# Edge chunks of 256 in place of 512, two to a slot, in a graph layer on one core

## The chip, the cores and the metric

The kernel runs on one core of one Trainium2 chip. The metric is the device time of one execution in microseconds. A measurement of this kernel is the median of its executions. A profiled execution gives a trace; its span is the time from the first to the last instruction of the program.

## What is computed

6250 nodes of 256 features, 200,000 edges sorted by their target. One graph layer and one layer of experts follow each other; the part that the change touches is the attention over edges.

```python
proj = (x @ gat_w.T).reshape(n, NH, FOUT)              # 4 heads of 64
e = leaky_relu(s_src[src] + s_tgt[tgt], 0.2)           # a score of each edge and head
exp_e = exp(e - max(e))
denom = segment_sum(exp_e, tgt)
agg = segment_sum(proj[src] * attn[:, :, None], tgt)   # attn = exp_e / denom[tgt]
deg = segment_sum(ones, src)
perm = argsort(deg + deg_noise)                        # order of the nodes for the scan
y = mamba(x[perm], ...)                                # a state space scan along the nodes
```

Behind it stand an output of gates and two matrices, a layer norm, and the experts (top 2 of 8).

## The kernel before

All engines run programs of their own that meet at semaphores; the order of work on each is written out by hand. The stages are: `front` (layer norm, the rows `proj` with the scores of each node, written to a table in HBM), then the edges, which run through three stages beside other work, then `nodes`, `plan` and `experts`.

**Edges.** 49 tiles hold 128 nodes each. The sorted edges are cut into chunks of 512, and a chunk that has edges of two tiles is done once for each: at most 391 + 48 = 439 of them, 440 slots. `tile_of` holds the tile of each slot. A slot gathers its 512 rows from the table (`gather`, line 567: four indirect DMAs by GpSimd, of 128 rows each), brings the targets of its edges relative to the tile (`rows`, line 575, by the SP queue) and makes a matrix of ones from them (`one_hot`, lines 628 and 633, ScalarE). TensorE turns it (`turn`, line 663) and multiplies it with the tile's scores (`spread`, line 670). ScalarE copies both out (`keep_turned`, lines 643 and 644). VectorE makes the weights of four slots at once (`logits`, lines 585 to 602), scales the gathered rows with them (`scale`, line 610). TensorE sums the scaled rows over the edges of a node, in one accumulation of four steps of 128 edges (`gather_sums`, line 683), and VectorE adds the sums to the tile's part of `ACC` (`add`, line 620). The tile's number comes from `tile_of` into a register of the engine's sequencer: by VectorE for `add` (line 615) and by TensorE for `spread` (line 668).

In slot S the engines work at different distances: ScalarE on S+5 and S+4, TensorE turns and spreads S+4 and sums S-2, VectorE adds S-3, makes logits from S on where S is a multiple of four, and scales S-1. GpSimd gathers ahead; a slot's buffer is free when the sums of the slot eight before are done (`free`). The row sums of successive slots alternate between two banks `fl_ps`, and the sums of a slot wait for the addition of the slot two before:

```python
        def edges_tensor(pe, S):
            if not early(S.number, 2):
                gather_sums(pe, S - 2)
            turn(pe, S + GU)
            spread(pe, S + GU)
```

**The stages.** 36 slots run beside the counting of degrees. The next 56 run beside the ranking of the nodes: in 49 of them a tile's 128 keys are compared with the keys of all tiles ahead of it (`compare`, line 866 on VectorE); ScalarE sums the result along the row (`add_up`, line 898) and TensorE along the column (line 921). Tiles with long and with short rows alternate (`tile_at`). 12 slots stand beside the sorting of the rows and the first preparation. The last 336 run in the main loop, 14 bodies of 32 positions with 24 edge slots in them: three positions of four have one. A body does two blocks of 224 nodes, 16 positions each, two positions for two states of the scan. An even position has VectorE's scan (line 1124), an odd one its read-out (line 1134) and the next inflow (line 1111). TensorE copies the rows of B and C for them (lines 1353 and 1363), sums the read-out (line 1375) and prepares the next block: at position 2 the projection of z (line 1382), at 4 the convolution (line 1407). ScalarE makes the decays (line 1251).

Of the kernel before, what the change touches and what calls it, by code (L numbers as in the profile page):

```python
# [7 lines left out]
ALU = mybir.AluOpType  # L8
# [7 lines left out]
P = 128  # L16
# [8 lines left out]
SC = 512  # L25
NJ = SC // P
ES = -(-E // SC)
NQ = ES + NT - 1
QT = 4
# [15 lines left out]
G_COUNT, G_RANK, G_INTRO, G_LEAD = 36, 92, 104, 5  # L45
PAIRS = G_INTRO + NC // 2 * GB
BX = DR + 2 * NS
# [91 lines left out]
def build(nc, a, out):  # L139
    ctx = ExitStack()  # L140
    with ctx:
# [9 lines left out]
        def stage(run, *more):  # L151
# [16 lines left out]
            "dst_rows": nc.dram_tensor("dst_rows", [QT * P, SC], BF16).ap(),  # L168
# [43 lines left out]
def front(nc, sem, w, a, dram, tiles):  # L212
# [8 lines left out]
    with ExitStack() as ctx:  # L221
# [6 lines left out]
        GF = OH[:].rearrange("p a j q -> p (a j q)").rearrange("p (v t e) -> p v t e", v=2, t=QT)  # L228
# [6 lines left out]
        LE, BK, AT, GE = sb("pt_le", [B, ES]), sb("pt_bk", [B, 1]), sb("pt_at", [B, 1]), sb("pt_ge", [B, QT * P])  # L235
        KC, CC, CI, QC = sb("pt_kc", [P, QT]), sb("pt_cc", [P, QT]), sb("pt_ci", [P, QT], I32), sb("pt_qc", [P, QT])
        GI, ROWS = sb("pt_gi", [P, 2, QT, SC], I32), sb("pt_rows", [P, QT, SC], BF16)
# [3 lines left out]
        pW, pRow, pCol = ps("px_pw", [P, KD, 2 * NH]), ps("pt_prow", [1, QT * P]), ps("pt_pcol", [P, QT])  # L241
        pS = ps("pt_ps", [P, NJ, P])
# [46 lines left out]
        def _(dve):  # L289
# [49 lines left out]
            def keep_src(t):  # L339
                dve.wait_ge(s["src"], t + 1)  # L340
                nc.vector.tensor_copy(srcT[:, t * P:(t + 1) * P, :].rearrange("p q j -> p j q"), pS[:]).then_inc(s["src_sb"], 1)
# [15 lines left out]
            done(nc.vector.tensor_scalar(LE[:], VF[:], TH[:], 0.0, ALU.is_lt, ALU.add, accum_out=BK[:]))  # L357
            done(nc.vector.tensor_tensor(AT[:], BK[:], w["part"][0:B, 0:1], ALU.add))
            nc.vector.tensor_scalar(GE[:], w["iota"][0:B, :], AT[:, 0:1], None, ALU.is_gt).then_inc(s["below"], 1)
# [5 lines left out]
            done(nc.vector.tensor_copy(tile_of[:], pRow[:]), wait=False)  # L365
# [4 lines left out]
            for g in range(NR):  # L370
# [9 lines left out]
                if 2 <= g < 2 + QT:  # L380
                    edge_values(g - 2)
                if 3 <= g < 3 + QT:
                    keep_src(g - 3)
# [57 lines left out]
        def _(pe):  # L441
# [6 lines left out]
            pe.wait_ge(s["below"], 1)  # L448
            nc.tensor.matmul(pRow[:], w["ones"][0:B, 0:1], GE[:], start=True, stop=True)
# [22 lines left out]
            def turn_src(t):  # L472
                pe.wait_ge(s["values"], 2 * t + 1)
                if t:
                    pe.wait_ge(s["src_sb"], t)
# [4 lines left out]
            for t in range(NT):  # L480
# [3 lines left out]
                if t % TG == 4 and 3 <= t // TG < 3 + QT:  # L484
                    turn_src(t // TG - 3)
# [1831 lines left out]
```

## Time and profile before

| | us |
|---|---|
| median of three executions | 3828.01 |
| the lowest of them | 3826.2 |
| the profiled execution | 3836.66 |
| its span | 3834.9 |

In the profile PE is TensorE's matrix work and PEld its loading of weights, DVE is VectorE, ACT ScalarE, POOL GpSimd; a q behind the name is the engine's sequencer. L and a number is a line of the kernel. A released wait is put down to the semaphore that came last. Over the span DVE is busy for 2666.3 us (70%), POOL 2647.0 us (69%), PE 2901.6 us (76%) and ACT 2164.3 us (56%). The main loop lies from about 917 to 2880 us, the ranking stage from about 440 to 775 us.

### The profile page before, as it was taken

Reading aid. Unit: us, or ns where it says so; the run is one execution under the profiler, and the core shown is the slowest. Engines: PE = TensorE matmul, PEld = TensorE weight load, DVE = VectorE, ACT = ScalarE, POOL = GpSimd, SP = SyncE. Lnnn points to the kernel's source line nnn. Section 1 sums busy time; section 2 is a strip of 40 time slices with the busy share of each in tenths; the row PEclk is TensorE's granted clock in tenths of the full one; section 3 lists DMA queues with packets and bytes.
Section 4 is the critical chain, followed back from the end, with each engine's and each line's share of the span. In section 5 each row is a group of like instructions: output and inputs, shape, how many; then the busy total and the mean of one; then the engine's idle time right before and its main releaser. Section 6 shows DMA issues by size and latency. Waiting matters only on the chain. (4 is left out here: it accounts for less than half of the span.)

```text
span 3834.9 us, 60997 instructions
## 1 busy us (share of the span) xinstructions
PE 2901.6 (76%) x16306; PEld 2156.8 (56%) x16307; DVE 2666.3 (70%) x4225; ACT 2164.3 (56%) x4819; POOL 2647.0 (69%) x2119
## 2 busy tenths in 40 slices
PE   6465566526788888888888888878884898659998
PEld 5455454415566565565665655656652454448887
DVE  7577566635988988988988889889883788511111
ACT  2322377716767777777777777777772665412222
POOL 2688788877777777777777777777773467424443
PEclk8788767758999999999999999999996999879999
DMA  6433444455444444444444444444465243157775
GB/s 210 114 84 82 134 105 106 116 168 135 120 125 119 124 120 118 125 121 121 122 121 120 122 120 124 121 119 126 121 113 135 55 107 98 69 132 143 143 143 105
DMA packets 295783, 460.78 MB, mean 120 GB/s; under 512 B 59431, under 2 KB 217880, under 8 KB 295288
## 3 DMA queue, kind: packets, MB, share of 16 engines
q0 software_dynamic: 116320, 279.61, 30.9%
q1 hardware_dynamic: 179224, 178.73, 16.6%
q14 instruction: 180, 1.47, 0.1%
q8 instruction: 59, 0.97, 0.1%
HBM read 394.01 MB, written 63.43 MB: 119 GB/s over the span
## 5 line engine op out<-in xcount | busy, mean ns | idle before, releaser
L567 POOL DMA_INDIRECT el_g<-table,el_ix x1344 | 1546.1, 1150 | 412.2 <-issue 393.6
L683 PE MATMUL fl_ps<-el_g,el_oh 128*128 128x260 f32 x3520 | 953.4, 418 | 255.9 <-DVE el_g L610 207.7
L683 PEld LDWEIGHTS fl_ps<-el_g,el_oh 128*128 128x128 f32 x3520 | 693.9, 208 | 370.7 <-DVE el_g L610 215.7
L567 POOL DMA_INDIRECT el_g<-table,eg_src x436 | 592.0, 1358 | 155.5 <-issue 125.8
L610 DVE TENSOR_TENSOR el_g<-el_g,fl_pw 128x1024 f32<-128x1024 f32 x440 | 534.4, 1215 | 22.8 <-ACT fl_pw L654 22.8
L1124 DVE TENSOR_TENSOR_SCAN mb_h<-mb_dA,mb_zero,mb_dB 128x900 f32<-128x900 f32 x224 | 468.1, 2090 | 51.5 <-ACT mb_dA L1251 30.8
L1375 PE MATMUL fl_py<-mb_hc,ident 128*128 128x448 f32 x896 | 410.1, 582 | 0.0
L1251 ACT ACTIVATE mb_dA<-mb_dt,mb_a 128x224 f32<-128x224 f32 x900 | 382.7, 475 | 35.1 <-issue 21.0
L628 ACT ACTIVATE el_away<-el_dst,el_less 128x512 bf16<-128x512 bf16 x445 | 321.1, 722 | 108.3 <-DMA el_dst<-dst_rows 80.9
L2258 POOL DMA_INDIRECT out<-ex_y,ex_to x112 | 174.2, 1555 | 279.8 <-DVE ex_y L2217 255.1
L643 ACT CAST el_oh<-fl_ptx 128x512 f32<-128x512 bf16 x444 | 253.6, 571 | 191.0 <-PE fl_ptx L670 177.7
L663 PE MATMUL fl_ptx<-el_ident,el_oht 128*128 128x128 bf16 x1776 | 181.9, 228 | 180.6 <-ACT el_sx L644 164.5
L633 ACT ACTIVATE el_oht<-el_away 128x512 bf16<-128x512 bf16 x445 | 280.2, 630 | 34.4 <-PE fl_ptx L670 6.6
L663 PEld LDWEIGHTS fl_ptx<-el_ident,el_oht 128*128 128x128 bf16 x1776 | 138.0, 103 | 280.0 <-issue 156.5
L1111 DVE TENSOR_TENSOR mb_dB<-mb_u,fl_pb 128x896 f32<-128x896 f32 x225 | 242.9, 1079 | 50.8 <-PE fl_pb L1353 50.8
L2217 DVE TENSOR_TENSOR ex_y<-ex_py,ex_b 128x512 f32<-128x512 f32 x56 | 38.8, 692 | 330.5 <-PE ex_py L2179 330.5
L648 ACT ACTIVATE el_g<-el_dm 128x64 f32<-128x64 f32 x110 | 28.2, 256 | 420.8 <-DVE el_dm L601 420.8
L620 DVE TENSOR_TENSOR ACC<-ACC,fl_ps 128x260 f32 x440 | 183.3, 417 | 118.0 <-PE fl_ps L683 79.6
L1134 DVE TENSOR_TENSOR mb_hc<-mb_h,fl_pc 128x896 f32<-128x896 f32 x224 | 241.8, 1079 | 0.0
L2232 ACT COPY ex_xt<-ex_px 128x512 f32<-128x512 f32 x56 | 32.8, 586 | 345.8 <-PE ex_px L2153 345.8
L585 DVE TENSOR_REDUCE el_s<-el_sx 128x128 f32<-128x384 f32 x110 | 67.6, 614 | 227.0 <-DMA el_g<-table,eg_src 170.1
L1363 PE MATMUL fl_pc<-mb_parts,mb_sel 96*128 96x224 bf16 x448 | 85.4, 274 | 171.9 <-DVE mb_hc L1134 171.9
(306 smaller groups left out, 5524.7 us busy)
## 6 DMA issues: line engine op xcount, KB each, us to landing
el_dst<-dst_rows SPq DMA_DIRECT2D x446, 128.0 KB, 3.5
ex_w<-in_moe_W SPq DMA_DIRECT2D x56, 512.0 KB, 3.5
el_g<-table,el_ix POOLq DMA_INDIRECT x1344
ex_x<-routed_x SPq DMA_DIRECT2D x56, 257.0 KB, 2.8
el_g<-table,eg_src POOLq DMA_INDIRECT x436
mb_x<-sorted_x SPq DMA_DIRECT2D x30, 224.0 KB
table<-px_tr SPq DMA_DIRECT2D x7, 910.0 KB, 8.3
el_g<-in_x SPq DMA_DIRECT2D x7, 896.0 KB, 8.0
```

The lines of the kernel that those rows point to most:

```text
L567: pool.indirect_dma_start(out=G[b // GU][:, b % GU * NJ + j, :], out_offset=None, in_=dram["table"], in_offset=bass.IndirectOffsetOnAxis(a ...
L610: nc.vector.tensor_tensor(rows, rows, weight[:, at, :].unsqueeze(3).to_broadcast([P, NJ, NH, FO]), ALU.mult).then_inc(s["scaled"], 1)
L628: nc.scalar.activation(AWAY[:], DST[:, n % 4, :], ACT.Abs, bias=LESS[:, 0:1]).then_inc(s["away"], 1)
L633: nc.scalar.activation(OHT[:, n % RO, :], AWAY[:], ACT.Relu, bias=1.0, scale=-1.0).then_inc(s["hot"], 1)
L643: nc.scalar.copy(OH[:, n % (2 * GU)], pT)
L663: nc.tensor.transpose(pT[:, j, :], OHT[:, n % RO, j * P:(j + 1) * P], I16[:])
L683: mm = nc.tensor.matmul(pS[n % 2], OH[:, n % (2 * GU), j, :], G[n // GU % 2][:, n % GU * NJ + j, :], start=j == 0, stop=j == NJ - 1)
L1111: nc.vector.tensor_tensor(dB[:, :, :, 1:], wide_u, pB[:].unsqueeze(2).to_broadcast([P, 2, KD, TC]), ALU.mult).then_inc(s["dB"], 1)
L1124: nc.vector.tensor_tensor_scan(line(H[:]), line(dA[:, n % 2 * 2:n % 2 * 2 + 2]), line(dB[:]), ZERO[:, 0:1], ALU.mult, ALU.add).then_inc(s[ ...
L1134: nc.vector.tensor_tensor(HC[:, n % 2], H[:, :, :, 1:], pC[:].unsqueeze(2).to_broadcast([P, 2, KD, TC]), ALU.mult).then_inc(s["hc"], 1)
L1251: ins = nc.scalar.activation(dA[:, n % 4, k, 1:], DT[:, n // NS % 2, k, :], ACT.Exp, scale=A[:, k, n % NS:n % NS + 1])
L1375: mm = nc.tensor.matmul(pY[:], w["ident"][:], HC[:, n % 2, r], start=first and r == 0, stop=last and r == 1)
```

## The change

The chunks have 256 edges. A slot still takes 512 edges, as two halves; each half has its own tile, so 416 slots hold up to 832 chunks (782 + 48 are needed). The ranking stage has 32 slots in place of 56, with two tiles compared in a slot; the counting stage, the 12 slots behind the ranking and the loop keep their numbers of slots. Each half has its own accumulation of two steps, its own bank (the low half the one, the high half the other, in every slot) and its own addition; the high addition waits for the low one, as two halves may have the same tile. The sums of a slot wait for the additions of the slot just before. Both tile numbers are loaded, on VectorE and on TensorE. TensorE turns and spreads ahead of the row sums. The front finds 7 x 128 places of chunks in place of 4 x 128.

```diff
-ES = -(-E // SC)
+ES = -(-E // HE)
-QT = 4
+QT = 7
-G_COUNT, G_RANK, G_INTRO, G_LEAD = 36, 92, 104, 5
+G_COUNT, G_RANK, G_INTRO, G_LEAD = 36, 68, 80, 5
...
+        def tile(eng, p, h):
+            at = p.i * (2 * p.body) + (2 * p.n + h)
+            return eng.value_load(tile_of[0:1, bass.ds(at, 1)], min_val=0, max_val=NT - 1)
+
         def add(dve, p):
             q = p.number
-            k = dve.value_load(tile_of[0:1, bass.ds(q, 1)], min_val=0, max_val=NT - 1)
-            at = ACC[:, bass.ds(k, 1), :].rearrange("p o d -> p (o d)")
+            at = [ACC[:, bass.ds(tile(dve, p, h), 1), :].rearrange("p o d -> p (o d)") for h in range(2)]
             if not early(q, 1):
                 dve.wait_ge(s["added"], q)
+            dve.wait_ge(s["summed_low"], q + 1)
+            nc.vector.tensor_tensor(at[0], at[0], pS[0], ALU.add).then_inc(s["added_low"], 1)
+            dve.wait_ge(s["added_low"], q + 1)
             dve.wait_ge(s["summed"], q + 1)
-            nc.vector.tensor_tensor(at, at, pS[p.n % 2], ALU.add).then_inc(s["added"], 1)
+            nc.vector.tensor_tensor(at[1], at[1], pS[1], ALU.add).then_inc(s["added"], 1)
...
-            q, n = p.number, p.n
-            k = pe.value_load(tile_of[0:1, bass.ds(q, 1)], min_val=0, max_val=NT - 1)
+            n, k = p.n, [tile(pe, p, h) for h in range(2)]
             for j in range(NJ):
                 mm = nc.tensor.matmul(pX[:, j, :], OHT[:, n % RO, j * P:(j + 1) * P],
-                                      parts[:, bass.ds(k, 1), :].rearrange("p o c -> p (o c)"),
+                                      parts[:, bass.ds(k[j // HJ], 1), :].rearrange("p o c -> p (o c)"),
                                       start=True, stop=True, skip_group_check=True)
...
-            if not early(q, 2):
-
-                pe.wait_ge(s["added"], q - 1)
-            for j in range(NJ):
-                mm = nc.tensor.matmul(pS[n % 2], OH[:, n % (2 * GU), j, :], G[n // GU % 2][:, n % GU * NJ + j, :],
-                                      start=j == 0, stop=j == NJ - 1)
-            mm.then_inc(s["summed"], 1)
+            for h in range(2):
+                if not early(q, 1):
+
+                    pe.wait_ge(s["added" if h else "added_low"], q)
+                for j in range(HJ):
+                    at = h * HJ + j
+                    mm = nc.tensor.matmul(pS[h], OH[:, n % (2 * GU), at, :], G[n // GU % 2][:, n % GU * NJ + at, :],
+                                          start=j == 0, stop=j == HJ - 1)
+                mm.then_inc(s["summed" if h else "summed_low"], 1)
...
         def edges_tensor(pe, S):
+            turn(pe, S + GU)
+            spread(pe, S + GU)
             if not early(S.number, 2):
                 gather_sums(pe, S - 2)
-            turn(pe, S + GU)
-            spread(pe, S + GU)
...
-            tile_at = [t for u in range(NT // 2) for t in (u, NT - 1 - u)] + [NT // 2]
+            tile_at = [0] + [t for k in range(1, NT // 2 + 1) for t in (NT - k, k)]
...
+            both_of = lambda q: (2 * (q - first) - 1, 2 * (q - first))
...
-                    if first <= q < first + NT:
-                        compare(q - first)
+                    for r in both_of(q):
+                        if 0 <= r < NT:
+                            compare(r)
```

On VectorE, in an edge slot of the loop before (fl_ps holds the row sums, eg_tile the tile numbers, mb_h the states):

```order
L615 TENSOR_LOAD eg_tile
L615 ISA x2
L620 ISA [waits fl_summed,fl_added]
L620 TENSOR_TENSOR ACC<-ACC,fl_ps 128x260
L610 TENSOR_TENSOR el_g<-el_g,fl_pw 128x4x256 [waits fl_weight]
L1124 SCALAR_TENSOR_TENSOR mb_h<-mb_dA,mb_zero,mb_dB 128x900 [waits fl_h0,fl_hc,fl_dA,fl_dB]
```

The same slot now:

```order
L633 TENSOR_LOAD eg_tile
L633 ISA x2
L633 TENSOR_LOAD eg_tile
L633 ISA x2
L641 ISA [waits fl_summed_low,fl_added]
L641 TENSOR_TENSOR ACC<-ACC,fl_ps 128x260
L644 ISA [waits fl_summed,fl_added_low]
L644 TENSOR_TENSOR ACC<-ACC,fl_ps 128x260
L628 TENSOR_TENSOR el_g<-el_g,fl_pw 128x4x256 [waits fl_weight]
L1154 SCALAR_TENSOR_TENSOR mb_h<-mb_dA,mb_zero,mb_dB 128x900 [waits fl_h0,fl_hc,fl_dA,fl_dB]
```

A second load of a tile number and a second addition, which waits for the first, stand ahead of the scaling and the scan.

On TensorE, in the slot of the loop ahead of the convolution, before (mb_parts and mb_sel make the copies of B, fl_ptx holds the turned matrix):

```order
L1353 MATMUL fl_pb<-mb_parts,mb_sel 128x224 [waits fl_dB]
L1353 MATMUL fl_pb<-mb_parts,mb_sel 128x224
L683 MATMUL fl_ps<-el_g,el_oh 128x260 [waits fl_added,fl_turned_sb,fl_scaled]
L683 MATMUL fl_ps<-el_g,el_oh 128x260 x3
L663 MATMUL fl_ptx<-el_ident,el_oht 128x128 [waits fl_turned_sb,fl_hot]
L663 MATMUL fl_ptx<-el_ident,el_oht 128x128 x3
L668 TENSOR_LOAD eg_tile
L668 ISA x2
L670 ISA
L670 MATMUL fl_ptx<-eg_parts,el_oht 128x25 x4
L1375 MATMUL fl_py<-mb_hc,ident 128x448 [waits fl_hc]
```

The same slot now, from the copies of B on:

```order
L687 MATMUL fl_ptx<-el_ident,el_oht 128x128 [waits fl_turned_sb,fl_hot]
L687 MATMUL fl_ptx<-el_ident,el_oht 128x128 x3
L633 TENSOR_LOAD eg_tile
L633 ISA x2
L633 TENSOR_LOAD eg_tile
L633 ISA x2
L693 ISA
L693 MATMUL fl_ptx<-eg_parts,el_oht 128x25 x2
L693 ISA
L693 MATMUL fl_ptx<-eg_parts,el_oht 128x25 x2
L708 MATMUL fl_ps<-el_g,el_oh 128x260 [waits fl_added_low,fl_turned_sb,fl_scaled]
L708 MATMUL fl_ps<-el_g,el_oh 128x260
```

The turn and the spread stand ahead of the row sums, and the row sums' first half now waits for the low addition of the slot just before.

## Rows read from the trace of the kernel before

**Rows 1.** Busy time by stretch: us, PE, PEld, DVE, ACT, POOL, PEclk, DMA share, GB/s
```profile
495.60:745.00 249.40, 156.97 (x1594) 125.44 (x1590) 168.95 (x351) 189.07 (x255) 200.94 (x160) 0.71 0.42 107
929.30:2815.00 1885.70, 1562.25 (x8633) 1125.62 (x8632) 1674.52 (x2214) 1359.17 (x3321) 1489.00 (x1294) 0.97 0.47 121
```

**Rows 2.** Groups of the loop, 1046 to 2866 us: busy us, mean ns, idle before
```profile
L567 POOL DMA_INDIRECT el_g<-table,el_ix x1251 | 1439.9, 1151 | 381.7 <-issue 363.4 <-PE fl_ps L683 18.3
```

**Rows 3.** Timeline of POOL in the loop: start, us, idle before in brackets
```profile
1601.70 0.95 POOL L567 DMA_INDIRECT el_g<-table,el_ix  x1 [0.30 <-issue]
```

**Rows 4.** Waits of DVE in the loop, 1046 to 2866 us: total, times, longest
```profile
DVE mb_dB L1111 <- PE fl_pb L1353: 47.8, 26, 2.8
DVE ACC L620 <- issue: 32.5, 79, 0.6
DVE mb_h L1124 <- ACT mb_dA L1251: 29.2, 29, 1.1
DVE ACC L620 <- PE fl_ps L683: 28.7, 52, 0.8
DVE mb_h L1124 <- DVE mb_dB L1111: 18.2, 75, 0.8
DVE el_g L610 <- ACT fl_pw L654: 16.7, 26, 0.6
DVE el_s L585 <- ACT el_sx L644: 14.7, 26, 0.7
DVE el_s L585 <- DMA el_g<-table,el_ix: 2.8, 5, 0.7
```

**Rows 5.** Timeline of DVE in the loop, around a convolution
```profile
1694.95 0.62 DVE L1183 TENSOR_TENSOR mb_y<-mb_y,mb_sz 128x448 f32<-128x448 f32 x1
1695.89 0.42 DVE L620 TENSOR_TENSOR ACC<-ACC,fl_ps 128x260 f32 x1 [0.31 <-issue]
1696.23 1.21 DVE L610 TENSOR_TENSOR el_g<-el_g,fl_pw 128x1024 f32<-128x1024 f32 x1
...
1703.12 2.09 DVE L1124 TENSOR_TENSOR_SCAN mb_h<-mb_dA,mb_zero,mb_dB 128x900 f32<-128x900 f32 x1 [0.23 <-DVE mb_dB L1111]
...
1710.34 1.09 DVE L1111 TENSOR_TENSOR mb_dB<-mb_u,fl_pb 128x896 f32<-128x896 f32 x1 [2.68 <-PE fl_pb L1353]
```

**Rows 6.** Timeline of PE there
```profile
1692.31 1.93 PE L683 MATMUL fl_ps<-el_g,el_oh 128*128 128x260 f32 x8
1695.53 0.38 PE L663 MATMUL fl_ptx<-el_ident,el_oht 128*128 128x128 bf16 x4 [1.28 <-ACT el_sx L644]
...
1696.53 3.06 PE L1382 MATMUL fl_pm<-mb_xt,mb_wi 128*128 128x224 f32 x8
...
1709.95 0.36 PE L1353 MATMUL fl_pb<-mb_parts,mb_sel 96*128 96x224 bf16 x2
```

**Rows 7.** Line 615 on DVE's sequencer: duration ns min/median/max, first and last start
```profile
L615 DVEq TENSOR_LOAD <-eg_tile x440: 298/304/555, 150.8 to 2881.1; - x147
```

**Rows 8.** Timeline of all engines in the ranking stage
```profile
557.74 2.95 DVE L866 TENSOR_SCALAR rk_less<-rk_kb,rk_kc 128x5248 bf16<-128x5248 f32 x1
558.17 3.33 POOL L567 DMA_INDIRECT el_g<-table,eg_src  x1 [0.30 <-issue]
...
562.27 0.59 ACT L643 CAST el_oh<-fl_ptx 128x512 f32<-128x512 bf16 x1 [1.90 <-PE fl_ptx L670]
...
562.89 4.59 ACT L898 ACTIVATE rk_seen<-rk_less 128x5248 bf16<-128x5248 bf16 x1
...
570.46 0.72 ACT L628 ACTIVATE el_away<-el_dst,el_less 128x512 bf16<-128x512 bf16 x1
...
572.41 4.48 ACT L898 ACTIVATE rk_seen<-rk_less 128x5120 bf16<-128x5120 bf16 x1
```

**Rows 9.** Waits in the counting stage, 150 to 410 us
```profile
DVE el_s L585 <- DMA el_g<-table,eg_src: 70.8, 8, 9.9
```

More of the change, by code:

```diff
@@ L447, in _ @@
             mm.then_inc(s["score_w"], 1)
-            pe.wait_ge(s["below"], 1)
-            nc.tensor.matmul(pRow[:], w["ones"][0:B, 0:1], GE[:], start=True, stop=True)
+            pe.wait_ge(s["below"], 2)
+            nc.tensor.matmul(pRow[:], w["ones"][0:B, 0:1], GE[:, 0:512], start=True, stop=True)
+            nc.tensor.matmul(pRow2, w["ones"][0:B, 0:1], GE[:, 512:], start=True, stop=True)
             for t in range(QT):
@@ L493, in _ @@
                     pool.indirect_dma_start(
-                        out=GI[:, v, t, :], out_offset=None, in_=a[name].rearrange("(c e) -> c e", e=SC),
+                        out=GI[:, v, t, :], out_offset=None, in_=a[name].rearrange("(c e) -> c e", e=HE),
                         in_offset=bass.IndirectOffsetOnAxis(ap=CI[:, t:t + 1], axis=0)).then_inc(s["fetched"], 16)
@@ L522, in streams @@
         "cleared", "away", "hot", "turned_sb", "spread", "logit", "shifted", "weight", "scaled", "summed",
-        "added", "top", "all", "passed", "passed_sp",
+        "summed_low", "added", "added_low", "top", "all", "passed", "passed_sp",
         "weights", "set", "rate", "x", "xT", "xT_sb", "in", "z_in", "z_sb", "history", "xc",
@@ L861, in compare @@
                     if r:
-                        if r >= 2:
-                            dve.wait_ge(summed, max(r - 2, 1))
-                        if r >= 3:
-                            dve.wait_ge(added_up, r - 2)
-                        nc.vector.tensor_scalar(less[:, r % 2, 0:t * P], KB[:, 0:t * P], k, None, ALU.is_le).then_inc(below, 1)
+                        k_before = (r + 1) // 2 - 2
+                        if k_before >= 0 and r % 2:
+                            dve.wait_ge(summed, max(2 * k_before, 1))
+                        if k_before >= 1 and r % 2:
+                            dve.wait_ge(added_up, 2 * k_before)
+                        nc.vector.tensor_scalar(smaller(r), KB[:, 0:t * P], k, None, ALU.is_le).then_inc(below, 1)
                     done.wait()
@@ L902, in _ @@
                     edges_scalar(act, pair(q))
-                    r = q - first - 1
-                    if 1 <= r < NT:
-                        add_up(r)
+                    for r in both_of(q - 1):
+                        if 1 <= r < NT:
+                            add_up(r)
             @block.tensor
@@ L915, in _ @@
                     edges_tensor(pe, pair(q))
-                    r = q - first - 1
-                    if 1 <= r < NT:
+                    for r in both_of(q - 1):
+                        if not 1 <= r < NT:
+                            continue
                         t = tile_at[r]
@@ L920, in _ @@
                         for u in range(t):
-                            mm = nc.tensor.matmul(pC[:, u:u + 1], less[:, r % 2, u * P:(u + 1) * P], ONE[:], start=False,
+                            mm = nc.tensor.matmul(pC[:, u:u + 1], smaller(r)[:, u * P:(u + 1) * P], ONE[:], start=False,
                                                   stop=r == NT - 1 and u == t - 1, skip_group_check=True)
```

80 lines of the change are left out of this document (49 added, 31 removed).

## The prediction

> **What bounds the kernel now.** I read the windows by stage first [rows 1], then the groups, the waits and the timeline of the main loop [rows 2 to 6], and at the end the stage that ranks the nodes [rows 8]. The reader is to see that two stages matter and that GpSimd is full in both. In the 40 ranking slots of 495.6 to 745.0 us GpSimd is busy for 200.94 us with 160 gathers, four a slot. Each has 0.30 us of issue ahead of it [rows 3], so 200.94 + 160 x 0.30 = 248.9 of 249.4 us: no room, and a slot of 512 edges takes 6.235 us. In the loop, 27 half bodies (12 edge slots beside one block of 224 nodes, so 48 gathers each) take 1885.7 us, 69.84 us each. The 1251 gathers of a stretch of the loop took 1439.9 us busy and 381.7 us between them [rows 2], together 1821.6 us, and the stretch is 1820 us long. So GpSimd never really waits there either.
>
> VectorE is what the change loads, so the question is how far behind it stands. In the loop it is busy 1674.52 of 1885.7 us [rows 1], 62.0 us a half body, and the other 7.8 us are not free room. The waits [rows 4] say what they are. Six rows name another engine or a transfer as releaser: 47.8 + 28.7 + 29.2 + 16.7 + 14.7 + 2.8 = 139.9 us in 26 half bodies, 5.4 us each. The wait for a landed gather is only 2.8 us of it, so VectorE does not run on data that GpSimd brings late; its own order of work with TensorE's takes about as long as GpSimd's. The rest, 2.4 us, is its own: issue (32.5 us in all) and a scan that waits for VectorE's own product (18.2). So VectorE and its partners need 69.84 - 5.4 = 64.4 us a half body without any wait on others, and GpSimd needs 1821.6 x 48 / 1251 = 69.9, that is all of it.
>
> **What the change takes away.** The slots go from 440 to 416, and all 24 go in the ranking stage (56 slots to 32); the loop keeps 14 bodies of 24 slots and the same 96 gathers a body. In the ranking stage 49 slots compared one tile each; now 25 slots do it, two tiles in nearly all. Before, 49 x 6.235 = 305.5 us. What one slot now needs:
> - ScalarE: two slots with a long and a short sum took from 562.89 to 572.41 us without a gap [rows 8], 9.52 us. One slot's edge work leaves (570.46 to 572.41, 1.95 us): 7.6 us.
> - GpSimd: a gather under a long comparison of 2.95 us took 3.33 us [rows 8], where an undisturbed one takes 0.95 [rows 3]. Two slots took 12.47 us, of which 8 x 1.25 = 10.0 is gathering and 2.5 delay; a slot with both comparisons takes 5.0 + 2.5 = 7.5 us.
> - VectorE: busy 168.95 us in 40 slots [rows 1], 8.45 in two; without one slot's addition and scaling (0.42 and 1.21 [rows 5]) and with the low addition of 0.65 that is worked out below: 7.5 us.
>
> Three engines within 2% of each other do not run without friction, so I take 8.2 us, between 7.6 (ScalarE alone) and 9.6 (ScalarE with the 1.90 us that it idles for TensorE at 562.27 [rows 8] in every slot). 25 x 8.2 = 205 us, so the stage gives back 100 us; bounds 65 and 115.
>
> **What the change adds, all in the loop's terms.** A slot's sums are now two accumulations, each with its own tile, bank and addition.
> - The addition. A second TENSOR_TENSOR of 128 x 260 costs 0.34 us from start to start where nothing is waited for (1695.89 to 1696.23 [rows 5]). But the high addition waits for the low one by semaphore, with register arithmetic behind the wait. The nearest row is the scan behind VectorE's own product: idle 0.23 us [rows 5]. So the low addition takes 0.42 + 0.23 = 0.65 us instead of nothing, bounds 0.34 and 0.7. 12 x 0.65 = 7.8 us a half body.
> - The second tile number. The load of a register takes 0.304 us by itself [rows 7]; with the arithmetic around it and the preparation of one addition it fills the 0.94 us from 1694.95 to 1695.89 [rows 5]. I take 0.6 for one more, bounds 0.3 and 0.94. Mostly the sequencer does it under longer work. Where the operation ahead is short and itself had to wait, it shows: 0.31 us idle ahead of the addition at 1695.89, though the operation ahead took 0.62. There are four such places in a half body (32.5 us of issue in 26 half bodies is 1.25 us each, 0.31 apiece), and there the second load is not covered: 4 x 0.6 = 2.4 us, bounds 0 and 3.8.
> - The banks. Before, slots alternated between two banks, so the sums of slot S-2 needed only the addition of slot S-4. Now both banks serve every slot, and the sums need the addition of S-3, which VectorE does at the start of the very slot in which TensorE wants to sum. Queued behind the waiting sums in TensorE's order are the read-out sums, the projections and the next step's copies of B, and VectorE waits for the last. Where VectorE is the slower one this costs nothing, since TensorE idles there anyway. It costs where TensorE is the slower: from 1696.53 to 1710.31 us TensorE has no gap (projection of z, sums, convolution), and its copies of B release VectorE 2.68 us late [rows 5, 6]. Before, the sums of that slot began at 1692.31, ahead of VectorE's addition at 1695.89; now they begin behind the low addition, about 1696.9, and end 1.93 us later, so the projection starts near 1698.9 instead of 1696.53: 2.4 us later. VectorE reaches the same point later by three additions and one load, 3 x 0.65 + 0.6 = 2.55 us. So this wait stays about as it is (1.84 us a half body, 47.8 / 26), and so does the one for the sums behind it.
> - Row sums behind turn and spread. TensorE's waits for ScalarE's copy (1.28 us [rows 6]) no longer stand behind the sums, and ScalarE gets its tiles a sum earlier. I let the waits on ScalarE go nearly all: weights, turned rows and decays, (16.7 + 14.7 + 29.2) / 26 = 2.3 us, of which I take 2.1. Bounds: none of the 5.4 us goes and 2 are added, or all goes.
>
> Per half body: 64.4 + 7.8 + 2.4 + 3.3 = 77.9 us, 8.1 more than 69.84. GpSimd then has room, and a gather's wait for a free buffer will show. 28 half bodies: +227 us. In the counting stage VectorE waits 70.8 us for gathers in eight groups [rows 9], which hides four additions a group: 0. The front has six more index gathers and some short operations, and three additions stand behind the loop: +4 us together.
>
> One rule of the Trainium skill speaks against my price of the wait. The page "VectorE: DVE Perf Modes", section "The DRAIN you can't avoid", has it that a semaphore after each of a chain of VectorE operations costs nothing extra over one at the end. By it the addition would be 0.34 us, the half body 3.7 us shorter, the sum some 104 us lower. The trace does not agree here: two operations without a wait overlap by 0.08 us and the one that waits stands 0.23 us idle.
>
> The sum: the profiled execution took 3836.7 us (span 3834.9), 8.7 above the median of 3828.0. +227 - 100 + 4 = +131 us; on the scale of the median 3959, which I give as 3960, 3.4% slower.
>
> **Rivals.** "The gaps take it": all of the 5.4 us of waits goes, since TensorE's new order comes early enough, and half of the loads stay covered: 64.4 + 7.8 + 1.2 = 73.4 us, +3.6 x 28 = +101, and with -100 + 4 the time is 3833, no change. For it: VectorE's busy time with 12 x 0.42 us more is 67 us, still under 69.84. Against it: TensorE's gapless 14 us [rows 6], which starts later. "GpSimd stays the bound", the one on the other side: the additions cost 0.45 us or less, the loads are covered, and the waits go: 64.4 + 5.4 = 69.8 us, and GpSimd needs as much. The loop stays as it is and the ranking stage alone decides: -96 us, 3732, 2.5% faster. It decides from the point where VectorE's additions with their waits take less than 5.4 us a half body. Against it: the 0.23 us, and a convolution that does not get shorter. "TensorE's chain grows": the sums' wait for the addition delays TensorE in every slot with a projection, the waits go from 5.4 to 7.2 us instead of down: +12 x 28 = +336, 4068, 6% slower. That the change does not do what it says can't be: order and counts show it.
>
> **Chances.** My forecast (loop +5.5 to +10.5 us a half body) 0.62; the gaps take it 0.22; GpSimd stays the bound 0.08; TensorE's chain grows 0.08. A measurement tells about 2% from no change, that is 3751 and 3905 us. Within it lies the second case and a little of my own's lower end: same 0.25. Faster 0.08, slower 0.67. The range leaves out the fast case and the upper end of the last: the low end is the second case's 3833 with a little over, 3840, and the high end has +11.4 us a half body, 4055.
>
> **What would show it.** In the profile after: a half body near 78 us, VectorE busy near 67 of it, and GpSimd's idle time ahead of gathers released by the row sums instead of issue; 0.2 us or more idle between the two additions; the wait for the copies of B still near 1.8 us a half body; ranking slots near 8.2 us. I am wrong if the half body stays under 74 us, or if the ranking slot is over 9.5.

## The result, and the profile after

The changed kernel takes 4059.35 us (median of eight executions, 4055.57 to 4071.7) against 3830.2 for the kernel before: ratio 1.0603, 95% interval 1.0589 to 1.0616, so 6% slower. One of the eight executions of the kernel before took 4393.91 us, a slow one, and the ratio, which is one of means, leaves it out. I had forecast 3960 us and a range up to 4055. The sign was right; the size was not, and the time lies just outside the range.

Where the 228.9 us between the two profiled spans (3834.9 and 4063.8) come from, by the starts of VectorE's scalings of a slot's rows:

| stretch | before, us | after, us | difference, us | forecast, us |
|---|---|---|---|---|
| to the first scaling | 148.2 | 149.8 | +1.6 | in the +4 |
| the first 36 slots (counting) | 294.6 | 309.3 | +14.7 | 0 |
| from there to the loop (ranking) | 486.5 | 374.9 | -111.6 | -100 |
| 27 half bodies of the loop | 1885.7 | 2207.8 | +322.1 | +219 (8.1 each) |
| the rest | 1019.9 | 1022.0 | +2.1 | +8 for the last half body, and in the +4 |

So the loop decides, by 103 us more than forecast. (The rest came out small by luck: to the last scaling it takes 71.2 us instead of 61.5, behind it 950.8 instead of 958.4, and the runs of either kernel below have 950 to 956 there.) Busy time by stretch of the kernel after; the columns are those of [rows 1]. The first row is 24 ranking slots, the second the 27 half bodies, the third one run of row sums:

```profile
479.30:665.20 185.90, 130.83 (x1463) 102.43 (x1462) 166.44 (x350) 169.46 (x191) 154.69 (x101) 0.61 0.37 95
834.00:3041.80 2207.80, 1739.85 (x8637) 1281.67 (x8638) 1814.54 (x2538) 1362.93 (x3324) 1491.10 (x1295) 0.89 0.40 104
2034.70:2038.30 3.60, 3.58 (x8) 2.85 (x9) 3.58 (x5) 0.89 (x3) 0.00 (x0) 0.50 0.27 84
```

A ranking slot takes 185.9 / 24 = 7.75 us. A half body of the loop takes 2207.8 / 27 = 81.8 us instead of 69.84. GpSimd's busy time there has not changed (1491.1 against 1489.0 us), VectorE's rose by 140 us, 5.2 a half body. The granted clock fell from 0.97 to 0.89. The waits of VectorE, TensorE and GpSimd in 950 to 3050 us, 25.7 half bodies (total, times, longest; L641 is the low addition, L644 the high one):

```profile
DVE ACC L641 <- issue: 115.2, 101, 1.4
DVE mb_dB L1141 <- PE fl_pb L1383: 92.3, 29, 3.7
DVE mb_h L1154 <- ACT mb_dA L1281: 31.3, 39, 1.1
DVE ACC L641 <- PE fl_ps L708: 29.6, 53, 1.3
DVE ACC L644 <- PE fl_ps L708: 29.0, 70, 0.5
...
PE fl_ptx L693 <- issue: 209.3, 224, 1.4
PE fl_ps L708 <- DVE ACC L641: 123.7, 76, 4.0
PE fl_ptx L687 <- ACT el_sx L668: 90.5, 64, 2.9
...
POOL el_g L585 <- issue: 375.5, 1157, 1.7
POOL el_g L585 <- PE fl_ps L708: 303.6, 76, 7.7
```

Beside [rows 4] four things stand out. Ahead of the low addition VectorE now stands 115.2 us without waiting for anything (32.5 before). Its wait for the copies of B has doubled (47.8 to 92.3), and so has that for the row sums (28.7 to 29.6 + 29.0). Its waits for ScalarE's weights and turned rows have left the list. GpSimd, which hardly had to wait for a buffer before (18.3 us, [rows 2]), waits 303.6 us: it is no longer the bound.

Most of the half body's 11.9 us stand in VectorE's rows (means of 25 half bodies): 5.2 us more of work, 3.2 more without a wait ahead of the low addition, 1.3 between the two additions, and 7.1 us of waits on other engines instead of 5.3.

The timeline of VectorE about a convolution, the place of [rows 5]:

```profile
1976.14 0.43 DVE L641 TENSOR_TENSOR ACC<-ACC,fl_ps 128x260 f32 x1 [1.05 <-issue]
1976.71 0.43 DVE L644 TENSOR_TENSOR ACC<-ACC,fl_ps 128x260 f32 x1
1977.05 1.21 DVE L628 TENSOR_TENSOR el_g<-el_g,fl_pw 128x1024 f32<-128x1024 f32 x1
...
1988.94 1.08 DVE L1164 TENSOR_TENSOR mb_hc<-mb_h,fl_pc 128x896 f32<-128x896 f32 x1
1993.64 1.09 DVE L1141 TENSOR_TENSOR mb_dB<-mb_u,fl_pb 128x896 f32<-128x896 f32 x1 [3.63 <-PE fl_pb L1383]
```

The two loads of tile numbers show as 1.05 us ahead of the low addition (0.31 before). The high addition starts 0.57 us behind the low one: 0.43 of work and 0.14 idle. The wait for the copies of B behind the convolution is 3.63 us, where it was 2.68. TensorE, later in the same half body:

```profile
2028.78 0.39 PE L687 MATMUL fl_ptx<-el_ident,el_oht 128*128 128x128 bf16 x4
2030.39 0.35 PE L693 MATMUL fl_ptx<-eg_parts,el_oht 128*128 x4 [1.23 <-issue]
2034.72 3.80 PE L708 MATMUL fl_ps<-el_g,el_oh 128*128 128x260 f32 x8 [3.98 <-DVE ACC L641]
2038.32 2.81 PE L1405 MATMUL fl_py<-mb_hc,ident 128*128 128x448 f32 x4
```

Between turn and spread TensorE stands 1.23 us for its own two loads, and ahead of the sums 3.98 us for the low addition. Then the same eight matmuls take 3.80 us that take 1.93 in [rows 6]; the third window above shows them at a granted clock of 0.50, the lower of TensorE's two levels (1.2 GHz; 1.00 is 2.4 GHz).

### The profile page after: what moved, and what is told of

The parts are those of the page before. It is cut to its first block and busy times, and to the rows that moved or that the text cites. A ratio compares the mean times of both kernels' runs of the same rounds, so it can differ in the third digit from the quotient of the medians.

```text
span 4063.8 us, 64351 instructions
## 1 busy us (share of the span) xinstructions
PE 3052.1 (75%) x15928; PEld 2285.2 (56%) x15929; DVE 2801.2 (69%) x4569; ACT 2118.8 (52%) x4711; POOL 2576.6 (63%) x2029
## 5 line engine op out<-in xcount | busy, mean ns | idle before, releaser
L708 PE MATMUL fl_ps<-el_g,el_oh 128*128 128x260 f32 x3328 | 1038.3, 466 | 210.2 <-DVE ACC L641 209.7
L708 PEld LDWEIGHTS fl_ps<-el_g,el_oh 128*128 128x128 f32 x3328 | 720.9, 228 | 342.5 <-issue 208.8
L585 POOL DMA_INDIRECT el_g<-table,eg_src x340 | 513.0, 1509 | 134.5 <-issue 99.9
L628 DVE TENSOR_TENSOR el_g<-el_g,fl_pw 128x1024 f32<-128x1024 f32 x416 | 505.2, 1214 | 0.1
L1405 PE MATMUL fl_py<-mb_hc,ident 128*128 128x448 f32 x896 | 425.4, 603 | 0.0
L652 ACT ACTIVATE el_away<-el_dst,el_less 128x512 bf16<-128x512 bf16 x421 | 304.0, 722 | 104.0 <-DMA el_dst<-dst_rows 77.0
L693 PE MATMUL fl_ptx<-eg_parts,el_oht 128*128 x1680 | 136.0, 181 | 267.1 <-issue 267.0
L641 DVE TENSOR_TENSOR ACC<-ACC,fl_ps 128x260 f32 x416 | 174.4, 419 | 226.8 <-issue 135.2
L687 PEld LDWEIGHTS fl_ptx<-el_ident,el_oht 128*128 128x128 bf16 x1680 | 120.6, 99 | 324.0 <-issue 268.7
L693 PEld LDWEIGHTS fl_ptx<-eg_parts,el_oht 128*128 128x128 bf16 x1680 | 95.8, 99 | 325.9 <-issue 320.3
L1405 PEld LDWEIGHTS fl_py<-mb_hc,ident 128*128 128x128 f32 x896 | 198.3, 221 | 124.8 <-issue 105.2
```

Source lines behind the costliest of these rows:

```text
L585: pool.indirect_dma_start(out=G[b // GU][:, b % GU * NJ + j, :], out_offset=None, in_=dram["table"], in_offset=bass.IndirectOffsetOnAxis(a ...
L628: nc.vector.tensor_tensor(rows, rows, weight[:, at, :].unsqueeze(3).to_broadcast([P, NJ, NH, FO]), ALU.mult).then_inc(s["scaled"], 1)
L652: nc.scalar.activation(AWAY[:], DST[:, n % 4, :], ACT.Abs, bias=LESS[:, 0:1]).then_inc(s["away"], 1)
L687: nc.tensor.transpose(pT[:, j, :], OHT[:, n % RO, j * P:(j + 1) * P], I16[:])
L708: mm = nc.tensor.matmul(pS[h], OH[:, n % (2 * GU), at, :], G[n // GU % 2][:, n % GU * NJ + at, :], start=j == 0, stop=j == HJ - 1)
L1405: mm = nc.tensor.matmul(pY[:], w["ident"][:], HC[:, n % 2, r], start=first and r == 0, stop=last and r == 1)
```

## The experiments

Times of single executions are marked 1x; the kernel before took 3824 to 3835 us beside each. Half body and waits are means of 25 half bodies (all but the first and the last two), in us. Executions of one kernel lie up to 16 us apart (4055.6 to 4071.7 for the changed kernel), so where single executions differ by 20 us or less, the half body is the better measure.

| kernel | time | half body | VectorE: copies of B | VectorE: sums | VectorE: issue at additions | TensorE: for additions | TensorE: issue at spread | clock in the loop |
|---|---|---|---|---|---|---|---|---|
| before | 3830 | 69.9 | 1.81 | 1.10 | 1.23 | 0 | 1.48 | 0.96 |
| after | 4059 | 81.8 | 3.65 | 2.28 | 4.47 | 4.8 | 8.12 | 0.89 |
| e1_sums_first | 4077 (1x) | 81.8 | 4.13 | 0.89 | 5.11 | 16.5 | 0.45 | 0.88 |
| e2_pe_loads_early | 4012 (1x) | 80.2 | 2.76 | 1.46 | 4.62 | 10.2 | 0 | 0.89 |
| e3_dve_loads_early | 3962 (1x) | 78.1 | 3.50 | 3.16 | 0 | 3.4 | 7.68 | 0.91 |
| e4_before_wait | 3980 (1x) | 75.1 | 3.89 | 3.51 | 1.54 | 13.7 | 0 | 0.91 |
| e6_before_both | 3939 (1x) | 73.5 | 3.74 | 2.75 | 1.54 | 3.4 | 2.49 | 0.93 |
| e7_both_loads_early | 3877 (1x) | 75.1 | 2.53 | 1.16 | 0 | 6.6 | 0 | 0.93 |
| e8_third_bank | 4022 (1x) | 80.2 | 3.21 | 1.01 | 4.57 | 2.2 | 8.33 | 0.89 |
| e9_third_loads | 3917 (1x) | 76.3 | 2.59 | 0.83 | 0 | 2.4 | 0 | 0.90 |
| e10_scale_between | 3871 | 74.8 | 3.38 | 0.93 | 0 | 7.4 | 0 | 0.92 |
| e11_filler | 4082 (1x) | 82.8 | 3.36 | 3.59 | 4.57 | 0.4 | 8.82 | 0.93 |
| e12_filler_short | 4047 | 81.5 | 2.51 | 2.47 | 4.51 | 1.2 | 8.67 | 0.91 |
| e13_add_in_gaps | 3871 | 74.8 | 2.35 | 0.83 | 0 | 4.9 | 0 | 0.93 |

**The order on TensorE.** e1 puts the row sums ahead of turn and spread again.

```diff
         def edges_tensor(pe, S):
-            turn(pe, S + GU)
-            spread(pe, S + GU)
             if not early(S.number, 2):
                 gather_sums(pe, S - 2)
+            turn(pe, S + GU)
+            spread(pe, S + GU)
```

> The changed kernel with the row sums ahead of turn and spread again. If the new order helps (turn and spread no longer queue behind sums that wait for the addition), this is slower than the changed kernel's 4059 us: 4100 to 4180, with ScalarE's copies and VectorE's logits waiting for TensorE. If the new order is what makes TensorE's chain late, it is faster: 3960 to 4020. Within 15 us of 4059: the order does nothing.

4077 us, between the ranges expected. The half body is the same to 0.02 us; the loop only begins 11 us later (845.1 us against 834.0), so the new order helps the stages ahead of it. In the loop TensorE's waiting merely stands elsewhere: 16.5 us a half body for additions instead of 8.1 of issue and 4.8 for additions. The loads disappear behind the longer wait.

**The loads of tile numbers.** e2 moves TensorE's two loads for the next slot behind the row sums, e3 VectorE's two behind the scan or the read-out, where longer work covers them; e7 does both. The edit on VectorE (`slot`; on TensorE it reads alike):

```diff
-                        add(dve, S - 3)
+                        add(dve, S - 3, dve_tiles.pop(n))
...
+                    beside = pair_beside(Slot(M.i, n + 1)) if n + 1 < BODY else None
+                    if beside:
+                        dve_tiles[n + 1] = [tile(dve, beside - 3, h) for h in range(2)]
                     if steps:
```

> The changed kernel; in the loop TensorE loads the two tile numbers of the next slot behind the row sums instead of between turn and spread. Theory A (two loads on TensorE's sequencer hold up its chain; 8.1 us of issue idle ahead of the spread per half body, 1.5 before): the half body falls from 81.8 to about 78, 3950 to 3980 us. Rival B (the handover of the banks, the sums' wait for the addition, holds it up): the idle time moves to the sums' wait and the time stays at 4035 to 4065.

> The changed kernel; in the loop VectorE loads the two tile numbers of the next slot's addition ahead of logits and preparation, behind the scan or the read-out. Theory C (VectorE's own bubbles of 1.02 to 1.34 us, four in a half body, are on the path): the half body falls by 3 to 4.3 us, 3940 to 3975 us. Rival (TensorE's chain sets the pace): VectorE only waits longer for the copies of B and for the sums, 4030 to 4060.

> The changed kernel with the loads of tile numbers early on both engines, in the loop. Alone TensorE's gave 47 us and VectorE's 97. If they stand on different stretches of the chain they add up: 3905 to 3925, half body near 76. If one covers the other: 3950 to 3965.

e2 gives 47 us back, e3 97, both together 182, which is more than the sum (by half body 1.6, 3.7 and 6.7 us): while one engine's loads stand, the other engine's gain partly ends in a wait for it. So e2 lies between its two ranges (TensorE's issue is gone, and its waits for additions rise from 4.8 to 10.2 us), e3 in the range of its theory, and e7 below both of its own. With VectorE's loads early, its waits are (950 to 3000 us, 26.2 half bodies)

```profile
DVE mb_dB L1142 <- PE fl_pb L1388: 91.0, 26, 3.7
DVE ACC L645 <- PE fl_ps L709: 67.7, 79, 1.4
...
PE fl_ptx L694 <- issue: 202.4, 214, 1.4
```

and with both early (950 to about 2924 us, where the edge slots end, 26.3 half bodies; then a window of 27 half bodies, columns as above)

```profile
DVE mb_dB L1142 <- PE fl_pb L1388: 65.4, 26, 2.6
DVE ACC L645 <- PE fl_ps L709: 22.7, 54, 0.5
DVE ACC L642 <- PE fl_ps L709: 9.9, 29, 1.0
...
PE fl_ps L709 <- DVE ACC L642: 175.2, 79, 4.0
```

```profile
827.30:2855.50 2028.20, 1614.51 (x8628) 1193.10 (x8628) 1798.76 (x2535) 1358.62 (x3317) 1490.26 (x1292) 0.93 0.42 113
```

In e3 the wait for the row sums rises to 67.7 us at the high addition as long as TensorE still stands 202 us for its own loads; in e7 it is 22.7. What is left in e7, 5.2 us a half body over the kernel before, is mostly the second addition itself: VectorE is busy 1798.76 / 27 = 66.6 us instead of 62.0, and stands 1.4 us between the two additions.

**The banks.** e4 and e6 are the kernel before with the sums waiting for the addition of the slot just before instead of two before, e6 with TensorE's new order as well. There is one addition and one load as before.

```diff
-            if not early(q, 2):
+            if not early(q, 1):

-                pe.wait_ge(s["added"], q - 1)
+                pe.wait_ge(s["added"], q)
```

> The kernel before with the sums waiting for the addition of the slot just before, in the old order (sums ahead of turn and spread). The wait and the new order together cost 114 us (half body 73.5). If the wait alone is the cost, this is at least as slow: 3935 to 4000, since turn and spread queue behind the waiting sums. If the new order is the cost, it is near the kernel before: 3815 to 3850.

> The kernel before (chunks of 512, one addition a slot), with turn and spread ahead of the sums and with the sums waiting for the addition of the slot just before. Rival B (the handover by itself holds TensorE up): the half body goes from 69.8 to 72 to 75 us, 3890 to 3975. If the handover costs nothing without the second addition and the second loads: 3815 to 3850.

The wait alone makes the kernel before 145 us slower (3980 against 3835), and the new order gives 30 to 41 of them back (e6 is 114 us above the 3825 beside it); both lie in the ranges where the wait is the cost. In e6 the half body is 3.6 us longer, and VectorE's waits for the copies of B and for the sums are 3.6 us longer (1.81 + 1.10 to 3.74 + 2.75). Its rows (950 to 3000 us, 27.9 half bodies), for those of [rows 4]:

```profile
DVE mb_dB L1111 <- PE fl_pb L1353: 106.5, 29, 4.4
DVE ACC L620 <- PE fl_ps L683: 82.8, 90, 2.5
DVE ACC L620 <- issue: 42.3, 111, 0.6
```

e8 goes the other way: the changed kernel with three banks in rotation, so that the low sums need only the additions of the slot two before. For the third bank the weights are read from `G` in SBUF, where ScalarE writes them anyway, and their copy in PSUM and `weights_again` are gone. e9 is e8 with both loads early.

```diff
-        pS = [ps(f"fl_ps{b}", [P, 512])[:, 0:ROW] for b in range(2)]
-        pW = ps("fl_pw", [P, 512])
...
+        pS = [ps(f"fl_ps{b}", [P, 512])[:, 0:ROW] for b in range(3)]
+        bank = lambda p, h: pS[(2 * p.n + h) % 3]
...
-            nc.vector.tensor_tensor(rows, rows, weight[:, at, :].unsqueeze(3).to_broadcast([P, NJ, NH, FO]),
+            nc.vector.tensor_tensor(rows, rows, G[g][:, at, D:].unsqueeze(3).to_broadcast([P, NJ, NH, FO]),
...
-                    pe.wait_ge(s["added" if h else "added_low"], q)
+                    pe.wait_ge(s["added_low" if h else "added"], q if h else q - 1)
```

> The changed kernel with three banks for the sums in turn: the low sums need the high addition of two slots before, the high sums the low one of the slot before. The third bank is the one of the weights; VectorE scales with the weights that lie beside the gathered rows, and ScalarE's second exponential goes. Theory B (the handover): the waits of VectorE for TensorE's copies of B and sums fall by 2 to 4 us a half body, 3940 to 4005 us, and TensorE's clock in the loop rises above 0.89. If the handover is not the bound here: 4040 to 4065. The scaling reads two operands from SBUF now; if that slows it or the gathers, it shows in their durations.

> Third bank and both loads early. If all three parts add up, the half body falls to 72 to 74 us and the kernel to 3810 to 3850, near the kernel before; GpSimd's 69.8 us a half body is the floor (3740).

e8 gives 37 us back, between its two ranges; VectorE's two waits fall by 1.7 us where 2 to 4 were expected, and the half body by 1.6. e9's half body, expected at 72 to 74 us, is 76.3, and it is 39 us slower than e7 though its waits for sums are shorter, for another reason. GpSimd's gathers in e9 and in e7 (lines of the group view, 950 to 3000 us: count | busy us, mean ns | idle before):

```profile
L584 POOL DMA_INDIRECT el_g<-table,el_ix x1267 | 1627.2, 1284 | 386.2 <-issue 375.5 <-PE fl_ps L702 10.7
```

```profile
L585 POOL DMA_INDIRECT el_g<-table,el_ix x1261 | 1456.3, 1155 | 520.9 <-issue 386.1 <-PE fl_ps L709 134.9
```

A gather takes 1284 ns instead of 1155, and GpSimd's waits for a free buffer have gone (134.9 to 10.7 us): it is full again and sets the half body, 48 x (1.284 + 0.305) = 76.3 us. The longer ones lie beside VectorE's scaling, which now reads both inputs from SBUF: from 950 to 2800 us, gathers that overlap a scaling by more than 0.3 us and no scan take 947 ns on the mean in e7 (271 of them) and 1386 in e9 (294), the ones without either 980 and 987. So the scaling with both inputs in SBUF delays the gathers. The Trainium skill ("SBUF — State Buffer", section "SBUF: two separate sides") says that a VectorE operation with two SBUF inputs holds a port that it shares with GpSimd, against a GpSimd operation that reads SBUF. The longer gathers agree, though the runs do not show the port itself. The longer gathers also make e8 an impure test of the banks: part of what the third bank gave may have been lost to them. A third region inside the bank of the weights was not tried.

**VectorE's own order.** e10 is e7 with the scaling between the two additions; e13 is e7 with the additions of steps 1, 5, 9 and 13 moved into the step without an edge slot that stands ahead of each, behind its scan (a step is one of the sixteen positions of a half body). Part of e10's edit, then part of e13's:

```diff
             nc.vector.tensor_tensor(at[0], at[0], pS[0], ALU.add).then_inc(s["added_low"], 1)
+            if between:
+                scale(dve, between)
             dve.wait_ge(s["added_low"], q + 1)
...
-                        dve_tiles[n + 1] = [tile(dve, beside - 3, h) for h in range(2)]
+                        k = [tile(dve, beside - 3, h) for h in range(2)]
+                        if S:
+                            dve_tiles[n + 1] = k
+                        else:
+                            add(dve, beside - 3, k)
```

> The kernel with both tile-number loads ahead of their slots (3877 us, half body 75.1, VectorE idle 1.37 us a half body between the low and the high addition, 2.53 for the copies of B, 1.16 for the sums), and now in the loop the scaling stands between the low and the high addition. Theory 'VectorE's own wait': the 0.14 us between the additions is hidden 12 times a half body, so the half body falls by 1.4 us to about 73.7 and the time by about 40 to 3840, within 1% of the kernel before. Rival 'TensorE's chain': the high bank comes free 1.2 us later, the sums of the next slot wait for it, and VectorE's waits for the copies of B and for the sums grow by what it saved: half body 75 or over, 3870 to 3900 us.

> The kernel with both tile-number loads ahead of their slots (3877 us, half body 75.1; TensorE waits 6.6 us a half body for additions, the longest one 4.0 us in step 13, behind a step without an edge slot). Now the two additions that stood at the start of the slot behind such a step (4 of 12 slots a half body: steps 1, 5, 9, 13) stand inside the step without a slot, behind its scan. Theory 'TensorE's wait for the addition is paid for by VectorE later': TensorE's waits for additions fall to 3 us or less, its sums in step 13 take 2.0 us instead of 3.8, VectorE's waits for the copies of B and for the sums (3.7 us together) fall by 1 to 2 us: half body 73 to 74, 3815 to 3850 us, the same as the kernel before. Rival 'VectorE is full': it does the same work in another place, its waits move to other rows, and the half body stays at 75 within 0.5, 3860 to 3890 us.

e10: 3870.5 us, ratio 1.0119 [1.0102, 1.0136]. The 1.4 us between the additions are gone, but the half body falls by 0.3 only; the waits for the copies of B, the weights and the turned rows grow by 0.85, 0.6 and 0.7 us. The rival had the time right and the copies of B; the wait for the sums, which it named too, did not grow. e13: 3870.5 us, ratio 1.0118 [1.0101, 1.0135]. TensorE's longest wait for an addition is 2.1 us instead of 4.0, and a half body has 4.9 us of such waits instead of 6.6 (950 to 3000 us):

```profile
PE fl_ps L709 <- DVE ACC L642: 132.2, 129, 2.1
```

The half body stays at 74.8, so here too the rival had the time right: with the loads out of the way TensorE's waits for additions cost little. That VectorE is full, as it said, is not shown: it still waits 5.1 us a half body on other engines (5.6 in e7). None of the versions beats the kernel before; the best two stand 1.2% behind it.

**The clock.** e11 and e12 give TensorE matmuls of 128x64 in the waits of the changed kernel, 32 and 16 of them. They add no result: their target, 64 columns of the bank `fl_py`, is read by nobody. The edit of e12, in part:

```diff
+                def fill():
+                    for _ in range(16):
+                        nc.tensor.matmul(spare, w["ident"][:], w["ident"][:, 0:64], start=True, stop=True,
+                                         skip_group_check=True)
...
-                        edges_tensor(pe, S)
+                        edges_tensor(pe, S, fill if at == 13 else None)
```

> The changed kernel with 32 more matmuls of 128x64 (into columns of a bank that nothing reads; they add no result) in two of the sixteen steps of a half body: behind the spread of step 13, where TensorE otherwise stands 4.0 us for the addition, and ahead of the turn of step 0, where it stands 2.9 us for ScalarE. Theory 'the low clock costs': the row sums behind these two waits take 2.0 us again instead of 3.8 and the matmuls behind them 1.7 instead of 2.8, that is 5.7 us of TensorE a half body; the mean granted clock in the loop rises from 0.89 to 0.95 or more, VectorE's waits for the copies of B and the sums (6.2 us a half body) fall by 1 to 3 us and the time by 30 to 80 us to 3980 to 4030. Rival 'the clock is only a sign of waiting': the clock rises as well, but the half body stays at 81.8 within 0.4 and the time at 4045 to 4070, since VectorE and not TensorE sets the half body. Second rival: the filler outlasts the waits and delays the sums, the half body rises by up to 1 us, 4070 to 4100.

> The changed kernel with 16 more matmuls of 128x64 (into columns of a bank that nothing reads; they add no result) behind the spread of step 13 alone: 16 x 0.23 us = 3.7 us by the run with 32 of them (7.34 us), where TensorE otherwise stands 4.0 us for the addition. Theory 'the low clock costs': the row sums of that step take 2.0 us instead of 3.8 and the sum over the states behind them 1.7 instead of 2.8, so TensorE has back 2.9 us a half body; the half body falls by 0.5 to 2.5 us from 81.8 and the time by 15 to 70 to 3990 to 4045. Rival 'a sign of waiting only': the sums take 2.0 us again and the half body stays at 81.8 within 0.4, the time at 4045 to 4070: TensorE then merely waits longer in front of a later step.

e11 was badly sized: its matmuls took 7.34 us in place of a wait of 4.0, and step 0 has no edge slot, so only step 13 had them. It is 1 us a half body slower, as the second rival had it. e12 gave 4047.2 us, ratio 1.0576 [1.0558, 1.0593]; that interval overlaps the changed kernel's, so no gain is shown. The timelines of e11 and then of e12 about one step 13, with a window of e11's filler (columns as above):

```profile
2041.82 7.34 PE L1461 MATMUL fl_py<-ident 128*128 128x64 f32 x64
2048.99 1.97 PE L708 MATMUL fl_ps<-el_g,el_oh 128*128 128x260 f32 x8
2041.82:2049.16 7.34, 7.34 (x68) 7.34 (x68) 5.90 (x9) 4.24 (x11) 1.02 (x1) 1.00 0.43 115
```

```profile
2021.05 0.34 PE L693 MATMUL fl_ptx<-eg_parts,el_oht 128*128 x4 [1.26 <-issue]
2021.24 5.46 PE L1459 MATMUL fl_py<-ident 128*128 128x64 f32 x32
2026.49 3.63 PE L708 MATMUL fl_ps<-el_g,el_oh 128*128 128x260 f32 x8
2029.96 1.67 PE L1408 MATMUL fl_py<-mb_hc,ident 128*128 128x448 f32 x4
```

(Each matmul is two records.) In e11 the filler and the sums behind it ran at a granted clock of 1.00 in 21 of the 25 half bodies, and the sums took 1.97 us instead of 3.80. In e12 the filler varies from 3.76 to 7.07 us, as it began in part at the lower level, and the sums took 1.99 us in 8 half bodies and 2.95 to 3.78 in the others. So the filled wait often kept the clock up, and the half body did not fall: those 21 of e11 took 81.6 to 82.4 us (but their filler outlasts the wait by 3.3 us), those 8 of e12, whose filler fits into it, 80.5 to 84.5. This is what the rivals "a sign of waiting" say, for step 13.

For another place the traces show more. The projection of z, ahead of the convolution, runs in the changed kernel behind TensorE's wait of 2.9 us for ScalarE, which neither run filled. In the kernel before the projection took 1.76 us at a clock of 1.00 in 13 of the 25 half bodies; there the wait for the copies of B was 1.0 us and the half body 69.1. In the other 12 the clock was 0.65 on the mean, the wait 2.7 us and the half body 70.8. One half body of the first kind, then the projection of the changed kernel whose wait of 3.63 us stands above:

```profile
2117.97 1.76 PE L1382 MATMUL fl_pm<-mb_xt,mb_wi 128*128 128x224 f32 x8
2130.10 1.09 DVE L1111 TENSOR_TENSOR mb_dB<-mb_u,fl_pb 128x896 f32<-128x896 f32 x1 [0.97 <-PE fl_pb L1353]
...
1980.64 2.64 PE L1412 MATMUL fl_pm<-mb_xt,mb_wi 128*128 128x224 f32 x8
```

In the changed kernel 24 of 25 half bodies are of the slower kind (clock 0.60 on the mean, wait 3.7 us); the one at full clock waited 2.8. That the lower clock makes these waits longer fits the rows, but no run changed it there by itself, so its share of the 11.9 us stays open.

## Why the prediction missed

**The ranking stage.** Forecast 8.2 us a slot and 100 us back; measured 7.75 and 111.6. GpSimd has no gap but issue there, over the window of 24 slots above:

```profile
L585 POOL DMA_INDIRECT el_g<-table,eg_src x101 | 155.4, 1538 | 31.5 <-issue 30.2 <-PE fl_ps L708 1.4
```

So GpSimd still sets this stage; its sum of 7.5 us was 0.25 too low, and the friction that I added to come to 8.2 was not there.

**The counting stage.** Forecast 0, since VectorE's waits for gathers hide four additions a group [rows 9]. Those waits did shrink (70.8 to 58.0 us), but the stage is 14.7 us longer, 0.41 a slot. GpSimd has no gap there but issue, 0.30 us a gather in both kernels, and its gathers take 1821 ns instead of 1724 on the mean (150 to 410 us, before and after): 4 x 0.097 = 0.39 us a slot.

```profile
L567 POOL DMA_INDIRECT el_g<-table,eg_src x130 | 224.1, 1724 | 39.6 <-issue 38.7 <-PE fl_ps L683 0.9
L585 POOL DMA_INDIRECT el_g<-table,eg_src x123 | 224.0, 1821 | 37.5 <-issue 37.2 <-PE fl_ps L708 0.3
```

I had looked at the waiting engine and not at the one that was full. Gathers beside VectorE's counting (tiles `dg_ha`, `dg_hb`) take 2.42 us before and 2.57 after, the others 0.95 in both; why the former grew was not tested.

**The additions.** Forecast 0.65 us for the low one, of which 0.23 waiting. Measured 0.57, of which 0.14 waiting. The operation that waits starts 0.14 us after the end of the other, where one that does not wait started 0.08 us before it [rows 5]. By the Trainium skill ("VectorE: DVE Perf Modes", section "The DRAIN you can't avoid") the semaphore would cost nothing extra; the trace still disagrees. But e10, which takes the idle time away, gains only 0.3 us a half body: the idle time is there and was still worth little in the sum.

**The second tile number on VectorE.** Forecast 2.4 us a half body; measured 4.47 - 1.23 = 3.2. With the additions, VectorE's own need came out as forecast: 81.8 less 7.1 of waits on others is 74.7, against 74.6.

**The banks.** This is the step that failed: "So this wait stays about as it is (1.84 us a half body, 47.8 / 26), and so does the one for the sums behind it." They went from 2.9 to 5.9 us. All the waits on others came to 7.1 us a half body where I had put 3.3, and 3.8 x 27 = 103 us is the loop's whole excess; 3.0 of the 3.8 are these two waits. Three things were missing. I counted the second load on VectorE and put the one on TensorE at nothing, though it stands bare between a short turn and the spread (1.48 to 8.12 us a half body). I set a TensorE that begins 2.4 us later against a VectorE that comes 2.55 us later, as if the two delays ran side by side. They run in one circle: the sums wait for VectorE's addition, the projection and the copies of B stand behind the sums, and VectorE waits for the copies. What either engine loses inside it the other waits for. And I took the 14 us of [rows 6] for what TensorE needs in every half body; they show one with the projection at the lower clock (3.06 us), and the mean of 1.84 us was made of waits of 1.0 and 2.7.

e6 shows the circle without the second load and the second addition (+3.6 us). e2 takes away 1.7 of the 3.0 us by which the two waits rose, e8 1.7, together 3.4; e7, with both engines' loads out of it, leaves them at 3.7 against 2.9 before. The clock is not the whole of it: in e4, where the wait for the addition is all that was changed, the projection ran at full clock in 21 of 25 half bodies, and the wait for the copies of B was still 3.9 us instead of 1.0.

**The waits on ScalarE.** Forecast: 2.1 of 2.3 us go. Measured: those for weights and turned rows went (1.2 us), that for the decays stayed (1.08 and 1.20).

**The rivals.** "TensorE's chain grows" named 7.2 us of waits, +12 us a half body and 4068 us, where 7.1, +11.9 and 4059 were measured. I gave it 0.08; the row that spoke for it, TensorE's gapless 14 us [rows 6], I had used only against the rivals that make the kernel faster. "GpSimd stays the bound" needed additions with their waits below 5.4 us a half body; they took 0.57 x 12 = 6.8.

## What to carry to other kernels

When a buffer is given up earlier than before (here a bank for each half in place of two in turn), follow the wait round: if what stands behind it on its engine releases the engine that it waits for, the two delays add up and do not cover each other. Count a new register load on every engine that makes it; one behind short work is paid in full, and placed a step ahead behind long work it costs next to nothing: in this kernel that alone is worth 182 us. Look at a wait in every half body before its mean is used: the mean of 1.8 us here stood for two kinds, 1.0 and 2.7. In a stage where one engine has no gap, look at how long that engine's operations get, before the waits of the others are counted as room.

## What the runs showed of the hardware

- Two loads of a tile number with their arithmetic stand bare for 1.05 us on VectorE and 1.23 us on TensorE behind short operations, about 0.7 more than one (0.31 on VectorE and 0.51 on TensorE in the kernel before, at 1695.89 and 1696.42 us).
- After TensorE's waits (3.98 us in the rows above) the granted clock of the row sums was 0.50 and they took 3.80 us instead of 1.93. With the wait filled by matmuls of 128x64 (e11), the sums ran at 1.00 and took 1.97 us in 21 of 25 half bodies.
- A scaling with both inputs in SBUF takes the same time as one with the weights in PSUM (1218 and 1214 ns), yet a gather beside it and no scan takes 1386 ns instead of 947.
